# Attention head stage: addends of each output stored side by side, product pairs with the distance innermost and three columns repeated, head loops unrolled

### Which function is being tuned?

```
kv  = einsum('bhil,bhjl->bijhl', ctx, ctx)          # 8 x 8 channel pairs of each head
y   = causal_convolution(kv, ssm_kernel) + kv * D
out = einsum('bijhl,bhil->bjhl', y, layernorm(x))   # 8 addends for each output channel
x   = x + out
x   = x + moe(layernorm(x))
```

### What does the change do?

- The pairs of a head are laid out channel j outermost and distance d innermost. In front of the 40 pairs stand 15 more: a copy of the last 15, which are those of channels 5, 6 and 7 (three repeated columns of five distances). A copy on ScalarE (VectorE for head 0) makes them after GpSimd's multiplication. A convolution takes 55 pairs for each batch and tile instead of 40.
- The 8 addends of each output channel are stored side by side: five by the first weighting operation (as before 640 elements a partition), three by the second (384 as before). The sum reads 1,024 contiguous elements a partition, where it read 1,152 with a stride of 8. There are no unwritten slots and no clearing of them. `terms` is one tile of three buffers instead of two tiles of two.
- qx holds 15 channels a head instead of 12, three repeated in front as well: each of its four evacuations is three copies instead of two.
- The loops over heads are unrolled on all engines. GpSimd's `split_lo` stands after heads 5, 7, 10, 12 and 14, and three come after the last head. Before, they stood after heads 3, 7 and 11, with five after the last head.
- On ScalarE the last `split_hi` stands ahead of the four copies of X and no longer behind them, and the first one stands behind the copy of the queries to qT. Expert weights are assigned to the three load buffers in another order.

```diff
-    RAW = (1, 0, 1, 2, 0, 1, 2, 0)
+    LEAD = G // 2 - 1
+    GQ = LEAD + GX
+    FIRST = LEAD * ND
+    PAIRS = FIRST + G * ND
+    RAW = (0, 1, 2, 0, 1, 2, 0, 1)
...
         def products(engine, h, s):
 
-            k = head_channels(kx, h)
-            return engine.tensor_tensor(kv[s].rearrange("p t (b d j) -> p (t b) d j", b=B, d=ND),
-                                        k.unsqueeze(2).to_broadcast([P, LT * B, ND, G]), windows(k, ND, 1), ALU.mult)
+            k = kx[:, :, h, 0:G]
+            pairs = kv[s].rearrange("p t (b n) -> p (t b) n", b=B)[:, :, FIRST:PAIRS]
+            return engine.tensor_tensor(pairs.rearrange("p m (j d) -> p m j d", d=ND),
+                                        k.unsqueeze(3).to_broadcast([P, LT * B, G, ND]),
+                                        grid(kx[:, :, h, 0:1], (G, 1), (ND, 1)), ALU.mult)
+
+        def wrap_products(copy, s):
+
+            pairs = kv[s].rearrange("p t (b n) -> p (t b) n", b=B)
+            return copy(pairs[:, :, 0:FIRST], pairs[:, :, PAIRS - FIRST:PAIRS])
...
-            four_heads(0, first=True)
-            split_lo(0, RAW[0])
-            with pool.Fori(1, H // 4 - 1) as g:
-                four_heads(g)
-                split_lo(g, g - 1)
-            four_heads(H // 4 - 1)
-            for e in range(3, E):
+            for h in range(1, H):
+                if h >= 4:
+                    pool.wait_ge(s_conv, h - 3)
+                products(nc.gpsimd, h, h % 4).then_inc(s_kv, 1)
+                if h in split_after:
+                    split_lo(split_after[h], RAW[split_after[h]])
+            for e in range(len(split_after), E):
                 split_lo(e, RAW[e])
...
+                wrap(2 * e, 2 * e + 1)
+                act.wait_ge(s_lo, e - 2)
                 load_raw(act, slice(e, e + 1), RAW[e])
-                if e >= 3:
-                    split_hi(e - 1)
+                split_hi(e - 1)
+            split_hi(E - 1)
...
             for c in range(B // 2):
                 act.wait_ge(s_back, c + 1)
                 nc.scalar.copy(X[:, 2 * c:2 * c + 2, :], X1_ps[c // 2][:, c % 2 * 2:c % 2 * 2 + 2, :]).then_inc(s_kept, 1)
-            split_hi(E - 1)
...
-                tt(to[:, :, 0:PAIRS].rearrange("p m (d j) -> p m d j", d=ND), y, windows(q, ND, 1), ALU.mult)
-                tt(windows(to[:, :, PAIRS + 1:PAIRS + 1 + G], ND - 2, G + 1), y[:, :, 1:ND - 1],
-                   q.unsqueeze(2).to_broadcast([P, LT * B, ND - 2, G]), ALU.mult).then_inc(s_qkv, 1)
+                tt(grid(to[:, :, LEAD:LEAD + 1], (G, G), (ND, 1)), grid(y[:, :, FIRST:FIRST + 1], (G, ND), (ND, 1)),
+                   grid(q[:, :, h * GQ + LEAD:h * GQ + LEAD + 1], (G, 1), (ND, 1)), ALU.mult)
+                tt(grid(to[:, :, 0:1], (G, G), (LEAD, 1)), grid(y[:, :, LEAD:LEAD + 1], (G, ND), (LEAD, ND - 1)),
+                   grid(q[:, :, h * GQ:h * GQ + 1], (G, 1), (LEAD, 1)), ALU.mult).then_inc(s_qkv, 1)
...
-                total(o_mb[:, :, bass.ds(h * G, G)],
-                      terms[s // 2][:, s % 2].rearrange("p m (r j) -> p m j r", j=G)).then_inc(s_head, 1)
+                total(o_mb[:, :, h * G:(h + 1) * G],
+                      terms[:, h % 3].rearrange("p m (j r) -> p m j r", j=G)).then_inc(s_head, 1)
```

More of the change, by code:

```diff
@@ L53, in xattn_moe_kernel @@
     ND = G // 2 + 1
-    PAIRS = ND * G
-    ROWS = ND + G // 2
+    LEAD = G // 2 - 1
+    GQ = LEAD + GX
+    FIRST = LEAD * ND
+    PAIRS = FIRST + G * ND
     ZC = 512 // B
-    RAW = (1, 0, 1, 2, 0, 1, 2, 0)
+    RAW = (0, 1, 2, 0, 1, 2, 0, 1)
     CHUNKS = [slice(0, 2), slice(2, 4), slice(4, 6), slice(6, 7), slice(7, 8)]
@@ L95, in xattn_moe_kernel @@
         kx = sb("kx", [P, LT * B, H, GX])
-        qx = sb("qx", [P, LT * B, H, GX])
+        qx = sb("qx", [P, LT * B, H, GQ])
         oT = sb("oT", [P, LT, B, HD])
-        kv3 = sb("kv3", [P, LT, B * PAIRS])
-        terms = [sb(f"terms{i}", [P, 2, LT * B, ROWS * G]) for i in range(2)]
+        kv_own = [sb(f"kv{i}", [P, LT, B * PAIRS]) for i in (2, 3)]
+        terms = sb("terms", [P, 3, LT * B, G * G])
         toep = sb("toep", [P, 4, L])
         flt = toep[0:H, 3, :]
-        kpad = sb("kpad_sb", [H, L + P])
+        kpad = oT[0:H].rearrange("p t b c -> p (t b c)")[:, 0:L + P]
         skip_sb = sb("skip_sb", [H, 1])
@@ L153, in xattn_moe_kernel @@
         owner = sb("owner", [P, NBLK], I32)
-        routing = terms[1][:].rearrange("p s m r -> p (s m r)").bitcast(BF16)
+        routing = kx[:].rearrange("p m h c -> p (m h c)").bitcast(BF16)
         at_row, payload, w_pay = (
@@ L173, in xattn_moe_kernel @@
         hl = sb("hl", [P, 2, FT * P], F32R)
-        free_a = terms[0][:].rearrange("p s m r -> p (s m r)")
+        free_a = terms[:].rearrange("p s m r -> p (s m r)")
         free_b = C[:].rearrange("p b l -> p (b l)")
@@ L183, in xattn_moe_kernel @@
         kv = [free_b[:, i * LT * B * PAIRS:(i + 1) * LT * B * PAIRS].rearrange("p (t n) -> p t n", t=LT)
-              for i in range(3)] + [kv3[:]]
+              for i in range(2)] + [a[:] for a in kv_own]
         x1_banks, Z0, Z1 = ps("x1_banks", 4), ps("Z0"), ps("Z1")
@@ L217, in xattn_moe_kernel @@
         s_qT = sem("s_qT")
-        s_zero = sem("s_zero")
+        s_dup = sem("s_dup")
         s_kv = sem("s_kv")
@@ L275, in inside, with grid @@
             return not isinstance(i, int) or 0 <= n < NBLK
-        def windows(a, n, step):
+        def grid(a, outer, inner):
             dims = [list(d) for d in a.ap]
-            return bass.AP(a.tensor, a.offset, dims[:-1] + [[step, n]] + dims[-1:])
+            return bass.AP(a.tensor, a.offset, dims[:-1] + [[outer[1], outer[0]], [inner[1], inner[0]]])
         def load_raw(engine, e, s):
@@ L288, in load_raw, with evacuate @@
                 engine.dma_start(dst, src).then_inc(s_raw[s], 16)
-        def head_channels(a, h):
-            return a[:].rearrange("p m h c -> p m (h c)")[:, :, bass.ds(h * GX, G)]
         def products(engine, h, s):
-            k = head_channels(kx, h)
-            return engine.tensor_tensor(kv[s].rearrange("p t (b d j) -> p (t b) d j", b=B, d=ND),
-                                        k.unsqueeze(2).to_broadcast([P, LT * B, ND, G]), windows(k, ND, 1), ALU.mult)
-        def evacuate(copy, dst, bank, n):
+            k = kx[:, :, h, 0:G]
[6 more added lines that the diff above has]
+            return copy(pairs[:, :, 0:FIRST], pairs[:, :, PAIRS - FIRST:PAIRS])
+        def evacuate(copy, dst, bank, n, lead):
             m = n % 2 * B + n // 2 * HALF
             src = bank.rearrange("p (b h c) -> p b h c", b=HALF, c=G)
-            copy(dst[:, m:m + HALF, :, 0:G], src)
-            return copy(dst[:, m:m + HALF, :, G:GX], src[:, :, :, 0:GX - G])
+            if lead:
+                copy(dst[:, m:m + HALF, :, 0:lead], src[:, :, :, G - lead:G])
+            copy(dst[:, m:m + HALF, :, lead:lead + G], src)
+            return copy(dst[:, m:m + HALF, :, lead + G:lead + GX], src[:, :, :, 0:GX - G])
         def turns(engine, turn):
@@ L328, in _ @@
                 load_raw(sp, slice(e, e + 1), RAW[e])
[L329 to L332, removed]
+            for h in range(4, H):
+                sp.wait_ge(s_conv, h - 3)
+                sp.dma_start(toep[:, h % 4, :], toeplitz[:, h, :]).then_inc(s_toep[h % 4], 16)
             for c, tiles in enumerate(XN_CHUNKS):
@@ L351, in _ @@
         def _(pool):
-            nc.gpsimd.memset(kpad[:], 0.0).then_inc(s_kpz, 1)
+            nc.gpsimd.memset(kpad, 0.0).then_inc(s_kpz, 1)
             nc.gpsimd.memset(ident[:], 0.0).then_inc(s_ident, 1)
@@ L375, in _ @@
             iota(spare[:], [[P, NBLK]], base=K * T, rows=1)
-            for t in terms:
-                nc.gpsimd.memset(t[:].rearrange("p s m r -> p (s m r)"), 0.0).then_inc(s_zero, 1)
             pool.wait_ge(s_const, 11)
@@ L386, in split_lo @@
                 pool.wait_ge(s_hi, e + 1)
[L387 to L395, removed]
-            pool.wait_ge(s_kT, 4)
-            four_heads(0, first=True)
-            split_lo(0, RAW[0])
-            with pool.Fori(1, H // 4 - 1) as g:
-                four_heads(g)
-                split_lo(g, g - 1)
-            four_heads(H // 4 - 1)
-            for e in range(3, E):
+                nc.gpsimd.tensor_tensor(w_lo[:, e, :], w_raw[:, s, :], w_hi_f[:, e, :], ALU.subtract).then_inc(s_lo, 1)
+            split_after = {5: 0, 7: 1, 10: 2, 12: 3, 14: 4}
+            pool.wait_ge(s_kT, 4)
+            for h in range(1, H):
[5 more added lines that the diff above has]
+            for e in range(len(split_after), E):
                 split_lo(e, RAW[e])
@@ L446, in _ @@
             act.wait_ge(s_kpr, 1)
-            act.dma_start(kpad_d, kpad[:]).then_inc(s_kpd, 16)
+            act.dma_start(kpad_d, kpad).then_inc(s_kpd, 16)
             act.wait_ge(s_var, 1)
@@ L453, in _ @@
                 act.wait_ge(s_tr, n + 1)
-                evacuate(nc.scalar.copy, kx, Z[n // 2][:, n % 2, :], n).then_inc(s_kT, 1)
```

(97 more changed lines are left out.)

### Where does the old version spend its time?

The page is one execution under the profiler, slowest core; times in us unless marked ns, Lnnn a source line. Parts: engine busy times, 40 slices in busy tenths (PEclk is TensorE's granted clock), DMA queues, the critical chain, the costliest instruction groups (busy, mean ns, idle before and its releaser), DMA issues.

```text
span 177.7 us, 2855 instructions
## 1 busy us (share of the span) xinstructions
PE 129.0 (73%) x733; PEld 97.1 (55%) x734; DVE 116.1 (65%) x249; ACT 61.9 (35%) x136; POOL 105.3 (59%) x99
## 2 busy tenths in 40 slices
PE   4969499986676698294017799999999999992000
PEld 1356397533433388283012388888888888881000
DVE  0889945999999999749984654444444444440164
ACT  3093810320300420016092135555554655452000
POOL 8818595959359990002595774777777776435000
PEclk9999958999999999659755799999999999999555
DMA  4949642782611730000060332333232333112595
GB/s 152 331 105 269 187 142 68 193 231 79 209 30 30 225 129 4 0 0 0 0 217 23 89 98 66 93 104 118 85 112 99 109 89 98 59 59 89 171 349 189
DMA packets 17944, 20.86 MB, mean 117 GB/s; under 512 B 2096, under 2 KB 16464, under 8 KB 17936
## 3 DMA queue, kind: packets, MB, share of 16 engines
q1 hardware_dynamic: 10464, 9.96, 18.6%
q0 software_dynamic: 2208, 6.03, 11.2%
q10 hardware_dynamic: 5264, 4.77, 8.7%
HBM read 15.62 MB, written 5.14 MB: 117 GB/s over the span
## 4 chain that ended last, share of the span: by engine, by line
PE 50%; DVE 19%; DMA 13%; issue 7%; POOL 4%; SPq 3%; ACT 2%; DVEq 0%; POOLq 0%; ACTq 0%
DVE terms L550 6%; PE x_banks L929 6%; PE x_banks L931 6%; PE x_banks L930 6%; PE Z L827 4%; DVE oT L553 4%; PE Z L828 3%; PE Z L829 3%; DMA raw_q<-in_L_ffn_Wd 3%; PE Z L929 3%; POOL terms L409 3%; DMA oT<-choice_rows 3%; PE Z L931 3%; PE x_banks L835 3%; PE Z L964 3%
## 5 line engine op out<-in xcount | busy, mean ns | idle before, releaser
L387 POOL TENSOR_TENSOR w_lo<-raw_q,w_hi 128x1536 fp32r<-128x1536 f32 (+1 forms) x8 | 27.4, 3451 | 18.9 <-ACT w_hi L461 18.9
L553 DVE TENSOR_REDUCE oT<-terms 128x128 f32<-128x1152 f32 (+1 forms) x16 | 35.9, 2247 | 0.0
L432 POOL DMA_INDIRECT choice_rows<-terms,dst_row x23 | 22.7, 985 | 14.2 <-ACT terms L525 9.3
L414 POOL DMA_INDIRECT terms<-xn_rows,src_tok x23 | 22.7, 985 | 8.9 <-issue 3.4
L461 ACT CAST w_hi<-raw_q 128x1536 fp32r<-128x1536 f32 x8 | 11.8, 1472 | 36.1 <-issue 26.9
L550 DVE TENSOR_TENSOR terms<-Z,qx 128x640 f32<-128x640 f32 (+1 forms) x32 | 20.6, 692 | 4.5 <-PE Z L829 4.3
L550 DVE TENSOR_TENSOR C<-x_banks,C 128x256 f32<-128x256 f32 x23 | 9.8, 424 | 18.5 <-ACT C L511 18.5
L929 PE MATMUL x_banks<-w_hi,xh 128*128 x46 | 20.0, 436 | 0.0
L296 POOL TENSOR_TENSOR C<-kx 128x640 f32 (+1 forms) x11 | 14.6, 1343 | 7.1 <-ACT kx L304 4.3
L550 DVE TENSOR_TENSOR xl<-x_banks,xh 128x256 fp32r<-128x256 f32 x23 | 9.8, 424 | 13.6 <-ACT xh L505 13.6
L931 PE MATMUL x_banks<-w_hi,xl 128*128 x46 | 18.1, 394 | 0.0
(11 more groups left out here) (153 smaller groups left out, 269.2 us busy)
## 6 DMA issues: line engine op xcount, KB each, us to landing
toep<-kpad SPq DMA_DIRECT2D x16, 128.0 KB, 3.1
raw_q<-in_L_ffn_Wg ACTq DMA_DIRECT2D x6, 256.0 KB, 2.7
raw_q<-in_L_ffn_Wu ACTq DMA_DIRECT2D x6, 256.0 KB, 3.0
raw_q<-in_L_ffn_Wd ACTq DMA_DIRECT2D x6, 256.0 KB, 4.7
X<-in_x SPq DMA_DIRECT2D x2, 512.0 KB, 4.6
C<-in_ctx SPq DMA_DIRECT2D x2, 512.0 KB, 6.7
xn_rows<-raw_q SPq DMA_DIRECT2D x3, 256.0 KB, 2.5
C<-choice_rows SPq DMA_DIRECT2D x3, 256.0 KB, 4.2
```

The costliest lines, as they stand in the source:

```text
L387: nc.gpsimd.tensor_tensor(w_lo[:, bass.ds(e, 1), :], w_raw[:, bass.ds(s, 1), :], w_hi_f[:, bass.ds(e, 1), :], ALU.subtract).then_inc(s_lo, 1)
L414: pool.indirect_dma_start(rows[:, k % 4, :], None, xn_d, bass.IndirectOffsetOnAxis(ap=src_tok[:, k:k + 1], axis=0)).then_inc(s_gath[k % 4] ...
L432: pool.indirect_dma_start(y_d, bass.IndirectOffsetOnAxis(ap=dst_row[:, n:n + 1], axis=0), ys[:, n % 4, :], None).then_inc(s_scat[n % 4], 16)
L553: return nc.vector.tensor_reduce(dst, a, AX, op)
```

### How long did it take before?

| | us |
|---|---|
| time before, median of 3 runs | 177.94 (176.1 to 179.92) |
| the profiled execution, its own time | 179.48 |
| span of the profiled execution | 177.7 |
| PE busy | 129.0 (73%) |
| DVE busy | 116.1 (65%) |
| POOL busy | 105.3 (59%) |
| ACT busy | 61.9 (35%) |

### What was predicted before the run?

The prediction took VectorE to set the pace of the head stage, before and after the change. From 178 us it took 10 for the heads and 3 for the operation behind them, giving 165 us, range 160 to 171.

### Did it help?

Faster: a run takes 7.1% less time than it did.

The kernel after takes 165.33 us (median of 10 runs, 164.17 to 168.68) against 178.61 us before (median of 10, 176.1 to 179.99): faster, ratio 0.9288 with a 95% interval of 0.9237 to 0.9339. The profiled execution after has a span of 164.8 us, against 177.7 us. Medians are over all runs and ratios over the fast ones alone, since some executions of every kernel here fall into a slower state, 1 to 2% longer.

The account below looks back on a forecast made before the run.

Parts of the forecast that it names:

- The sum costs about 1.3 us at most: VectorE's sum in each head: 1,024 contiguous elements should take some 1.3 us at most, instead of 2.24 us.
- VectorE still sets the pace, at 2.6 us a head; the other engines lose slack but stay below: Head stage: VectorE falls from about 3.4 to 2.6 us a head; other engines lose slack but stay below that.
- the forecast's own 2.3 us: TensorE's convolutions in each head: from 320 to 440 columns, three times 0.55 us becoming three times 0.75, 2.3 us.
- About 10 us from the heads: Head stage: 0.8 us less for each of ten steady heads, a little less for those at the start, together about 10.
- not 8: Steady part of the head stage: 0.8 us less a head for ten heads.
- about 2 had been meant: Start of the head stage: a little less than 0.8 us gained a head, since these also wait for routing matmuls.
- GpSimd at 3.2 us a head is nearly absorbed by the four buffers: Heads 5 to 14: GpSimd needs close to 3.2 us a head; four pair buffers of lead should nearly absorb it.
- About 3 us from a collision behind the heads: Behind the heads: a 3.29 us VectorE operation coincides with GpSimd's last subtraction; that should end earlier, saving about 3 us.
- The way to end slower, TensorE at half clock: TensorE falls to half clock in its waits: convolution 4.5 us a head, time about 190 us; slower given 0.03.
- The sum of 165 us: Whole kernel: 178 less 10 from the heads and 3 from behind them gives 165 us.

### Why was the prediction right, and where a step of it missed?

The main cause of the 13.3 us is the order of the addends of VectorE's sum. It had read 1,152 elements a head at a stride of 8, in 2,239 ns; it now reads 1,024 side by side, in 1,208 ns. The kernel before with nothing changed but a contiguous sum took 165.84 us, against 178.77 us for the kernel before and 165.33 us for the whole change. The kernel after with nothing changed but the stride put back took 171.35 us. So with the rest of the change in place the order is worth 6.0 us; alone it gains about as much as the whole, since it does not pay for the longer convolutions that the whole change needs.

- **The sum costs about 1.3 us at most.** Right: 1.21 us, though the working was loose. It took the slope of two tiny contiguous sums (286 ns for 128 elements, 205 ns for 64), 1.27 ns an element, and left out what the two points give for a sum of no elements, 124 ns; the line through them gives 1.42 us. The experiments give the slopes cleanly: at a stride of 8, 1,152 elements took 2,247 ns (mean of the 16 sums before) and 1,024 took 2,006, so 1.9 ns an element; side by side they took 1,343 and 1,208 ns, so 1.05 ns. The Trainium skill, "Vector Engine (DVE) Microarchitecture Reference", section "Measured stream behaviour on trn2", says that a port streams at the full rate, 1.054 ns an element, only while its elements come in runs of at least two adjacent words that start on an 8-byte boundary. The slopes agree with that, and the strided one lies inside the page's range of 1.7 to 2.5 ns, measured there on a program with two sources, for elements that hop one by one.
- **VectorE still sets the pace, at 2.6 us a head; the other engines lose slack but stay below.** This step missed. VectorE needs only 2.32 us a head (1.28 for the weightings and 1.21 for the sum, which overlap by 0.17; the forecast left the overlap out), and TensorE became the bound: it is busy in 27.30 of 27.30 us over the ten heads from 5 to 15, 2.73 us a head. The convolution was sized nearly right (2.21 us measured, 2.3 forecast), but it was compared with VectorE by itself. TensorE's other work was left out of the comparison: in the ten heads, beside 22.1 us of convolutions, four matmuls of x of 0.86 us and one block of attention outputs of 1.75 us, 5.2 us. With these 0.5 us a head added, even the forecast's own 2.3 us would have come out above 2.6. With the convolutions cut from 440 to 320 columns, and VectorE's work kept, the time fell to 161.47 us; had VectorE set the pace it would have stayed.
- **About 10 us from the heads.** Right in sum, 10.0 us in the traces, with other parts. Ten heads of the steady part gave 6.2 us (33.49 us to 27.33 us between two weightings) and not 8. The start gave 3.4 us (the weighting of head 5 begins at 32.00 us and not 35.40), where about 2 had been meant, and what lies between the last weighting and the small operation behind the heads 0.4 us. The start was not shortened mainly by the sum. The weighting of head 3 was waiting for its convolution, and it began 2.8 us earlier (before, then after):

```profile
28.53 1.29 DVE L550 TENSOR_TENSOR terms<-Z,qx 128x640 f32<-128x640 f32 x2 [4.29 <-PE Z L829]
```

```profile
25.78 1.29 DVE L554 TENSOR_TENSOR terms<-Z,qx 128x640 f32<-128x640 f32 x2 [1.48 <-PE Z L828]
```

  Before, TensorE stood 2.3 us waiting for the copy of the queries, which stood behind a wait for expert weights in ScalarE's order, and then ran 16 small routing matmuls at a granted clock of 0.50 (1.2 GHz) and the convolution of head 3 at 0.52. After, it did not wait and ran at 1.00 (the matmuls in the kernel before, in the kernel after, and in the kernel before with only the sum made contiguous):

```profile
21.64 3.58 PE L835 MATMUL x_banks<-wr_c,raw_q 128*128 128x8 f32 x16 [2.31 <-ACT raw_q L469]
```

```profile
21.58 1.85 PE L834 MATMUL x_banks<-wr_c,raw_q 128*128 128x8 f32 x16
```

```profile
21.59 1.95 PE L835 MATMUL x_banks<-wr_c,raw_q 128*128 128x8 f32 x16 [2.18 <-ACT raw_q L469]
```

  With the stride put back in the kernel after, the weighting of head 5 began 14.8 us after the first weighting, against 14.6 us in the kernel after and 19.4 us in the kernel before, so this gain hardly needs the sum. With only the sum made contiguous in the kernel before, head 5 began at 32.67 us, but there the wait for the queries stayed (2.18 us) and the clock did not: it was 1.00 in the routing matmuls and fell to 0.55 only at 25.5 to 28.4 us. That those 2.7 us follow from the shorter sum is not shown.
- **GpSimd at 3.2 us a head is nearly absorbed by the four buffers.** It held: the waits of VectorE end with a convolution, and TensorE has no gap from 14.9 us on that GpSimd would have caused. But with shorter convolutions the order of the weight work set the time at once, so little of that slack is left.
- **About 3 us from a collision behind the heads.** Right: an operation on eight elements took 3,367 ns while GpSimd subtracted, and 173 ns after; the work behind it starts 3.1 us sooner by that. With only ScalarE's last high-part copy moved in the kernel before, the time fell from 178.77 to 176.11 us by the medians (176.11 is that of four runs from 173.91 to 177.41), and the operation took 170 ns.
- **The way to end slower, TensorE at half clock.** It did not happen: its granted clock is 1.00 from 14.8 to 59.3 us, where it has no idle time. It was the kernel before that ran at half clock for a while (0.76 on average from 14.0 to 28.5 us), a cost that the forecast did not count. What makes the clock fall is not settled: after the same wait of about 2.2 us it was 0.50 in one kernel and 1.00 in another.

The sum of 165 us came out partly by luck, as two errors were of opposite sign: the steady heads gave 6.2 us and not 8, and the start gave 3.4 us and not about 2.

### What carries over to other kernels?

When a sum over a short axis sets the pace, look first at the order in which it reads: here the same sum cost 1.9 ns an element at a stride of 8 and 1.05 ns side by side, and the writer paid nothing for scattering (831 ns against 827 ns for a weighting that now writes in runs of five). What it cost was elsewhere, in convolutions of 440 columns instead of 320: 3.9 us. Before you call an engine "below the pace", add all that it does in the stretch, not only the operation that the change makes longer. And when an operation on a few elements shows microseconds, suspect a collision: see what GpSimd does at that moment, and move that.

### What did the runs show that was not expected?

The collision that the change removed behind the heads it made anew in front of them. VectorE's timeline of the kernel after, and GpSimd's:

```profile
13.49 1.22 DVE L302 COPY C<-C 128x240 f32<-128x240 f32 x1
14.63 1.21 DVE L554 TENSOR_TENSOR std<-var,rstd 128x8 f32<-128x8 f32 x1
```

```profile
12.34 2.23 POOL L295 TENSOR_TENSOR C<-kx 128x640 f32<-128x640 f32 x1 [7.79 <-ACT kx L311]
14.53 2.50 POOL L295 TENSOR_TENSOR kv<-kx 128x640 f32<-128x640 f32 x2
```

The copy of 240 elements, which the change added, takes VectorE 1.22 us and ends 0.14 us after GpSimd's multiplication, while ScalarE makes the same copy of a later head in 0.40 us; the first convolution starts at 14.86 us, later than the 14.00 us before. Two things here are as they were before the change: GpSimd's first multiplication takes 2.23 us where its others take 1.25 (before, the first two took 3.46 us together), and the operation behind the copy, on eight elements (`std`), takes 1.21 us beside GpSimd's next multiplication (1.23 before). That the copy's stall is GpSimd's doing rests on these times alone; no run moved it. Through the heads nothing of the kind shows: the weightings, which read PSUM and SBUF, and the sums, which read one operand, took the same time beside a GpSimd that is busy in 25.33 of 27.30 us. The Trainium skill, "SBUF — State Buffer", section "Who interferes with whom", says that a VectorE instruction with at most one SBUF input and outside the 2-port modes does not contend with GpSimd; the trace agrees.

The order in which VectorE reads PSUM made no difference to be seen at these sizes. The second weighting of 384 elements reads the convolved pairs three elements at a time, 4 apart; it took 546 ns, against 559 ns before, when 384 were read in runs of 8.
